# A graph-attention pass on one core: DVE adds the gathered rows for every second pair, and weighs one head of four in place of two

## The chip, the core and the metric

The kernel runs on one core of a Trainium2 chip. A core has a matrix engine (TensorE, in the profile PE, its weight loads PEld) that multiplies into PSUM, a vector engine (DVE), a scalar engine (ACT), a general engine (POOL), which here issues the gathers, and a queue engine (SP), which issues the other DMAs. They run side by side, each through its own list of instructions in order, and wait for each other on semaphores. The metric is the device time of one execution in microseconds. The kernel before takes 1870.54 us, the median of three runs (1870.22 to 1871.34).

## The reference, cut to what matters

Four graph layers run one after the other over 3125 nodes with 256 features and 53,125 edges, sorted by destination; each adds its output to `x`. The change is in the last, a GATv2 layer with 4 heads of 64:

```python
x_l = (x @ W_l.T + b_l).reshape(n, HEADS, DIMS)
x_r = (x @ W_r.T + b_r).reshape(n, HEADS, DIMS)
...                                     # every node also gets an edge to itself
s = x_l[src] + x_r[dst] + e_feat        # e_feat = edge_attr @ W_e.T
s = leaky_relu(s, 0.2)
alpha = einsum('ehc,hc->eh', s, att)
ex = exp(alpha - segment_max(alpha, dst)[dst])
out = segment_sum(ex / denom[dst] * x_l[src], dst)
```

For each edge it sums three terms, bends them, takes a dot product for each head, makes a softmax over the edges of one destination, and adds up the source rows weighed with it.

## The kernel before

The edges lie in tiles of 128 (one per partition), the nodes in 25 tiles. An *item* is one edge tile taken with one node tile that it has destinations in: 440 items. Two items are a *pair*, and the pass runs in steps, a pair in each (steps 0 to 219, then about 20 more without pairs). Four items are a *quad*, so a quad comes every two steps; 20 items (five quads) are a *group*, over which the softmax runs.

What a step s does, engine by engine (the code is written as one loop over steps for each engine, so the order in the loop's body is the order of the engine's instructions):

- POOL gathers for each item the 128 source rows of x_l, 260 columns wide (256 features and 4 columns of a linear part), into one of 44 places, `slots` (L1929; `slots` and `arena` are one memory). A place is used again when the quad that stood there was weighed by DVE (`weighed3`) and by ACT (`beside3`).
- TensorE forms the sums of the pair in two PSUM banks (`sums`): for each item three products with the destination's rows (L2002), one for the edge features (L2005), and, where DVE does not do it, one with the identity that adds the gathered rows (L2008), which as f32 is two instructions. The banks alternate between even and odd steps.
- DVE adds the gathered rows in PSUM in the other steps (`fill`, L2186), one instruction for the two items. `filled_by_dve(s)` says in which; `fills_to(s)` counts them for those that wait.
- ACT bends the sums into `soft` (`bend`, L2101 and L2102), when they are filled.
- DVE multiplies a quad of them by `att` (`scale_soft`, L2177) and reduces them to logits (`reduce_soft`, L2197). Scans and maxima over a group follow on DVE with small transposes on TensorE, then exponentials on ACT (L2132, L2133), which give the shares.
- 18 steps after its sums a quad is weighed: rows times shares into `weighted`. DVE does the first `DVE_HEADS` heads in one instruction (`weigh`, L2288); ACT does the rest with one instruction of 128x64 for each item and head (`beside`, L2147), and copies the shares beside them (`shares_beside`, L2153). `weighted` has room for two quads.
- TensorE adds up a weighed item by its one-hot matrix (`collect`, L2071), in the two steps after; DVE adds that to `acc` (`add`, L2302), and once a group rescales it (`rescale`, L2274).

On ACT an even step has the scalings first, then the bend, then the shares; an odd step has a bend. On DVE an even step has an addition, the product with `att`, an addition and at the end the weighing; an odd step has an addition, the fill if there is one, an addition and the reduction.

In steps 1 to 18 and again after step 220 TensorE also forms sums for the nodes' edges to themselves (`own_sums`, L2027 to L2030), behind `sums` of an odd step.

Of the kernel before, what the change touches and what calls it, by code (L numbers as in the profile page):

```python
# [46 lines left out]
GROUPS = ITEMS // G  # L47
ROWS = HEADS * G
TERMS = 5
DVE_HEADS = 2  # L50


PAIRS = P // EDGE_DIM
# [22 lines left out]
def build(nc, io, out):  # L76
# [51 lines left out]
    with ctx:  # L128
# [1742 lines left out]
        pair_rows = attr_parts_d.rearrange("b p c -> (b p c)").rearrange("(k g e) -> k g e", g=EDGE_TILES, e=P)  # L1871

        def filled_by_dve(s):
            return s % 4 == 3

        def fills_to(s):
            return (s + 1) // 4

        def onehots_of(q):
            return (onehot[:] if q % 4 < 2 else late_onehots)[:, q % 2 * 4:q % 2 * 4 + 4, :]  # L1880
# [35 lines left out]
        with nc.Block() as block:  # L1916
            @block.gpsimd
            def _(pool):
                for t in range(ITEMS):
                    if t >= SLOTS // 2:  # L1920
                        s = (t - SLOTS // 2) // 2
                        if filled_by_dve(s):
                            pool.wait_ge(filled3, fills_to(s))
                        else:
                            pool.wait_ge(summed3, s + 1)
                    if t >= SLOTS:
                        pool.wait_ge(weighed3, (t - SLOTS) // 4 + 1)
                        pool.wait_ge(beside3, (t - SLOTS) // 4 + 1)
                    pool.indirect_dma_start(slots[:, t % SLOTS, :], None, l3_table,  # L1929
                                            bass.IndirectOffsetOnAxis(ap=src_idx[:, t:t + 1], axis=0)  # L1930
                                            ).then_inc(rows3_in[t % (SLOTS // 2)], 16)
# [55 lines left out]
            def _(pe):  # L1987
                tiles = {}

                def sums(s):  # L1990
                    q = s // 2
                    if 2 * s % G == 0:
                        tiles[2 * s // G] = item_tiles(pe, 2 * s, G)
                    pe.wait_ge(places3_in[q % 2], 16 * (q // 2 + 1))
                    if s >= 2:
                        pe.wait_ge(bent3, s - 1)
                    for j in range(2):
                        t = 2 * s + j
                        into = bank[s % 2 * 2 + j][:, 0:L3_COLS]
                        places = place_ring[:, q % 2, 0, t % 4 * P:(t % 4 + 1) * P]  # L2000
                        for k in range(3):
                            pe.matmul(into, places, xr_parts[:, bass.ds(tiles[t // G][t % G], 1), k, :].rearrange("p a f -> p (a f)"),  # L2002
                                      start=(k == 0), stop=False)
                        pe.wait_ge(attrs3_in[t % 8], 16 * (t // 8 + 1))
                        ins = pe.matmul(into, attrs_turned[:, t // 4 % 2, t % 4, :], we_parts[:], start=False, stop=filled_by_dve(s))  # L2005
                        if not filled_by_dve(s):
                            pe.wait_ge(rows3_in[t % (SLOTS // 2)], 16 * (t // (SLOTS // 2) + 1))
                            ins = pe.matmul(into, ident[:], slots[:, t % SLOTS, :], start=False, stop=True)  # L2008
                    ins.then_inc(summed3, 1)
# [87 lines left out]
            def _(act):  # L2097
# [6 lines left out]
                def bend(s):  # L2104
                    if filled_by_dve(s):
                        act.wait_ge(filled3, fills_to(s))
                    else:
                        act.wait_ge(summed3, s + 1)
                    if s >= 4:
                        act.wait_ge(reduced3, s // 2 - 1)  # L2110
                    bend_pair(soft[:, s // 2 % 2, s % 2 * 2:s % 2 * 2 + 2, :], banks[:, s % 2 * 2:s % 2 * 2 + 2, :]).then_inc(bent3, 1)
# [24 lines left out]
                def beside(q):  # L2136
# [6 lines left out]
                    for j in range(4):  # L2143
                        t = 4 * q + j
                        for hd in range(DVE_HEADS, HEADS):
                            d = slice(hd * HEAD_DIM, (hd + 1) * HEAD_DIM)
# [23 lines left out]
            def _(dve):  # L2170
# [108 lines left out]
                def weigh(q):  # L2279
# [4 lines left out]
                    if q >= 2:  # L2284
                        dve.wait_ge(collected3, 4 * q - 4)
                    at = 4 * q % SLOTS
                    cols = DVE_HEADS * HEAD_DIM
                    dve.tensor_tensor(weighted[:, q % 2 * 4:q % 2 * 4 + 4, 0:cols].rearrange("p i (h d) -> p i h d", h=DVE_HEADS),  # L2288
                                      slots[:, at:at + 4, 0:cols].rearrange("p i (h d) -> p i h d", h=DVE_HEADS),
                                      shares3[:, g % 2, 4 * k:4 * k + 4, 0:DVE_HEADS].unsqueeze(3).broadcast_to([P, 4, DVE_HEADS, HEAD_DIM]),  # L2290
                                      ALU.mult).then_inc(weighed3, 1)
# [248 lines left out]
```

## Time and profile before

| | |
|---|---|
| median of three runs | 1870.54 us |
| the profiled execution | 1871.41 us |
| its span, first to last instruction | 1869.5 us |
| TensorE busy in the span | 1432.5 us (77%) |
| DVE | 1389.8 us (74%) |
| POOL | 1039.9 us (56%) |
| ACT | 756.6 us (40%) |

The span goes through four layers, so these shares are means over stages with other limits. The rows further down are from the last layer's pass, which lies between about 1125 and 1813 us. In a row of a timeline the first number is the start in us from the span's begin, the second the duration; brackets give how long the engine was idle before and who released it. Durations on one engine can overlap a little, since an instruction starts while the one before it ends.

### The profile page before, as it was taken

What the parts mean: (1) busy time and instruction counts of PE and PEld (TensorE: products, weight loads), DVE (VectorE), ACT (ScalarE), POOL (GpSimd) and SP (SyncE); (2) the same over time, 40 slices, a digit from 0 to 9 for tenths busy, and PEclk for the clock granted to TensorE, in tenths of its full rate; (3) what the DMA queues carried; (4) which work ended last, traced back from release to release, by engine and by line L of the source; (5) the groups of instructions that cost most, each with busy time, mean ns of one, the idle gap of its engine ahead of it and who ended that gap; (6) DMA issues with size and microseconds to landing.
All of it is one profiled execution on the core that took longest, in us unless ns stands there. A gap on an engine that the chain in (4) does not pass through costs nothing. (4 is left out here: it accounts for less than half of the span.)

```text
span 1869.5 us, 37035 instructions
## 1 busy us (share of the span) xinstructions
PE 1432.5 (77%) x8212; PEld 957.0 (51%) x8212; DVE 1389.8 (74%) x3708; ACT 756.6 (40%) x2366; POOL 1039.9 (56%) x1187
## 2 busy tenths in 40 slices
PE   1755528757777777787774688999999999999887
PEld 1644527533334333343343456677776777767642
DVE  4878877756555555555574876799999999999967
ACT  0422208541111111111143672465565655655555
POOL 3255500037777777777723707677777777777400
PEclk9555555677776788767767799999999999999995
DMA  4677710147777777777734436466767666667522
GB/s 103 191 173 191 190 45 8 43 147 228 220 230 219 223 223 219 227 220 220 216 109 88 111 94 167 127 195 191 196 191 197 193 192 192 193 189 199 146 76 87
DMA packets 329791, 311.61 MB, mean 167 GB/s; under 512 B 173044, under 2 KB 267150, under 8 KB 328741
## 3 DMA queue, kind: packets, MB, share of 16 engines
q1 hardware_dynamic: 268485, 168.81, 32.0%
q0 software_dynamic: 45328, 123.85, 23.9%
q10 hardware_dynamic: 15808, 17.04, 2.8%
q8 instruction: 64, 1.05, 0.2%
q14 instruction: 106, 0.87, 0.2%
HBM read 230.71 MB, written 78.75 MB: 166 GB/s over the span
## 5 line engine op out<-in xcount | busy, mean ns | idle before, releaser
L1929 POOL DMA_INDIRECT arena<-l_table,src_idx x440 | 465.1, 1057 | 218.0 <-issue 100.6
L1200 POOL DMA_INDIRECT arena<-gcn_table,src_idx x440 | 418.9, 952 | 295.7 <-POOLq L1065 157.4
L1305 PE MATMUL banks<-arena,onehot 128*128 128x272 f32 x880 | 374.1, 555 | 149.9 <-DVE onehot L1316 53.0
L1351 DVE TENSOR_TENSOR acc<-acc,banks 128x272 f32 x440 | 192.7, 438 | 224.2 <-PE banks L1305 218.9
L1305 PEld LDWEIGHTS banks<-arena,onehot 128*128 128x128 f32 x880 | 195.2, 254 | 299.8 <-issue 108.0
L2101 ACT ACTIVATE x<-banks 128x512 f32<-128x512 f32 (+1 forms) x233 | 138.1, 593 | 274.9 <-PE banks L2008 132.5
L1259 ACT ACTIVATE place_ring<-banks,ones 128x512 bf16<-128x512 f32 x110 | 75.6, 687 | 426.7 <-PE banks L1291 425.5
L2002 PE MATMUL banks<-xr_parts,place_ring 128*128 x1320 | 219.9, 276 | 15.6 <-DMA place_ring<-places_d 8.0
L2147 ACT ACTIVATE x<-arena,wbuf 128x64 f32<-128x64 f32 x880 | 222.3, 341 | 2.3 <-PE banks L2071 1.5
L2302 DVE TENSOR_TENSOR acc<-acc,banks 128x264 f32 x440 | 185.1, 421 | 26.5 <-DVE acc L2302 14.4
L2008 PE MATMUL banks<-arena,ident 128*128 128x260 f32 x660 | 200.1, 385 | 0.0
L2002 PEld LDWEIGHTS banks<-xr_parts,place_ring 128*128 128x128 bf16 x1320 | 125.5, 98 | 79.3 <-issue 25.0
L2177 DVE TENSOR_TENSOR x<-x,tile_col 128x1040 f32<-128x1040 f32 (+2 forms) x123 | 144.9, 1178 | 19.4 <-ACT x L2102 19.4
L1316 DVE TENSOR_SCALAR onehot<-iota_b,place_cols 128x128 f32<-128x128 bf16 x440 | 136.3, 310 | 29.1 <-issue 9.0
L2071 PE MATMUL banks<-x,onehot 128*128 128x264 f32 x448 | 125.1, 400 | 18.9 <-issue 9.8
L834 PE MATMUL banks<-node_parts,place_ring 128*128 128x50 bf16 x1320 | 86.1, 215 | 68.5 <-DVE place_ring L862 66.6
L2197 DVE TENSOR_REDUCE wbuf<-x 128x16 f32<-128x1040 f32 x110 | 135.1, 1228 | 0.1
L2071 PE MATMUL banks<-x 128*128 128x264 f32 x432 | 118.2, 394 | 14.3 <-issue 10.1
L2005 PE MATMUL banks<-we_parts,place_ring 128*128 128x260 bf16 x440 | 120.5, 274 | 0.0
L834 PEld LDWEIGHTS banks<-node_parts,place_ring 128*128 128x128 bf16 x1320 | 71.0, 114 | 79.8 <-issue 45.4
L2071 PEld LDWEIGHTS banks<-x,onehot 128*128 128x128 f32 x448 | 80.9, 192 | 44.4 <-issue 33.0
L2008 PEld LDWEIGHTS banks<-arena,ident 128*128 128x128 f32 x660 | 100.0, 191 | 5.2
(394 smaller groups left out, 2352.2 us busy)
## 6 DMA issues: line engine op xcount, KB each, us to landing
onehots_d<-onehot SPq DMA_DIRECT2D x110, 256.0 KB, 2.6
onehot<-onehots_d SPq DMA_DIRECT2D x56, 256.0 KB
acc<-src_rows_d SPq DMA_DIRECT2D x110, 128.0 KB, 3.7
acc<-dst_rows_d SPq DMA_DIRECT2D x110, 128.0 KB, 4.2
places_d<-place_ring SPq DMA_DIRECT2D x110, 128.0 KB, 3.4
place_ring<-places_d SPq DMA_DIRECT2D x110, 128.0 KB
place_ring<-attr_parts_d SPq DMA_DIRECT2D x440, 32.0 KB
x<-onehots_d SPq DMA_DIRECT2D x54, 256.0 KB
```

Of the source, the lines that this page charges most:

```text
L834: pe.matmul(bank[slot][:, u * VALS:(u + 1) * VALS], place_ring[:, slot, 0, e], node_parts[:, part, :], start=(part == 0), stop=(part == 2))
L1200: pool.indirect_dma_start(g_ring[:, t % RING, 0:FEAT], None, gcn_table, bass.IndirectOffsetOnAxis(ap=src_idx[:, t:t + 1], axis=0)).then_in ...
L1305: pe.matmul(bank[u % ACC_BANKS][:, 0:GCN_COLS], onehot[:, u, :], g_ring[:, u, :], start=True, stop=True).then_inc(summed1, 1)
L1351: dve.tensor_tensor(into, into, bank[t % ACC_BANKS][:, 0:GCN_COLS], ALU.add).then_inc(added1, 1)
L1929: pool.indirect_dma_start(slots[:, t % SLOTS, :], None, l3_table, bass.IndirectOffsetOnAxis(ap=src_idx[:, t:t + 1], axis=0)).then_inc(rows ...
L2002: pe.matmul(into, places, xr_parts[:, bass.ds(tiles[t // G][t % G], 1), k, :].rearrange("p a f -> p (a f)"), start=(k == 0), stop=False)
L2008: ins = pe.matmul(into, ident[:], slots[:, t % SLOTS, :], start=False, stop=True)
L2071: pe.matmul(bank[5 + t % 3][:, 0:OUT_COLS], onehots_of(q)[:, t % 4, :], weighted[:, t % 8, :], start=True, stop=True).then_inc(collected3, 1)
L2101: act.activation(into[:, :, :, 0:HEAD_DIM], sums[:, :, 0:FEAT].rearrange("p i (h d) -> p i h d", h=HEADS), ACT.Relu)
L2147: act.activation(weighted[:, t % 8, d], slots[:, t % SLOTS, d], ACT.Identity, scale=shares3[:, g % 2, 4 * k + j, hd:hd + 1])
L2177: return dve.tensor_tensor(rows, rows, att_cols.unsqueeze(1).broadcast_to([P, n, L3_COLS]), ALU.mult)
L2302: dve.tensor_tensor(into, into, bank[5 + t % 3][:, 0:OUT_COLS], ALU.add).then_inc(added3, 1)
```

## The change

`DVE_HEADS` goes from 2 to 1: DVE weighs one head (128x256 for a quad instead of 128x512), ACT three (12 instructions for a quad instead of 8). `filled_by_dve` becomes true for every odd step instead of every fourth: DVE fills 110 pairs instead of 55, TensorE issues the identity products for 220 items instead of 330, and ACT's bends and POOL's gathers wait for the fill in these steps instead of for TensorE's sums.

```diff
-DVE_HEADS = 2
+DVE_HEADS = 1
...
         def filled_by_dve(s):
-            return s % 4 == 3
+            return s % 2 == 1
 
         def fills_to(s):
-            return (s + 1) // 4
+            return (s + 1) // 2
```

On DVE, in the middle of the pass, behind a weighing (L2288) of an even step and up to the next step's product with `att` (L2177), before, in an odd step without a fill (rows marked ISA compute an address):

```order
L2288 TENSOR_TENSOR x<-arena,wbuf 128x4x128
L2302 ISA
L2302 TENSOR_TENSOR acc<-acc,banks 128x264
L2302 ISA
L2302 TENSOR_TENSOR acc<-acc,banks 128x264
L2197 TENSOR_REDUCE wbuf<-x 128x4x4
L2302 ISA
L2302 TENSOR_TENSOR acc<-acc,banks 128x264
L2177 TENSOR_TENSOR x<-x,tile_col 128x1040
```

and the same place of the changed kernel:

```order
L2288 TENSOR_TENSOR x<-arena,wbuf 128x4x64
L2302 ISA
L2302 TENSOR_TENSOR acc<-acc,banks 128x264
L2186 TENSOR_TENSOR banks<-banks,arena 128x2x260
L2302 ISA
L2302 TENSOR_TENSOR acc<-acc,banks 128x264
L2197 TENSOR_REDUCE wbuf<-x 128x4x4
L2302 ISA
L2302 TENSOR_TENSOR acc<-acc,banks 128x264
L2177 TENSOR_TENSOR x<-x,tile_col 128x1040
```

The weighing is half as wide, and a fill stands between the two additions of the odd step.

On ACT, one quad behind the first exponentials (L2147 scalings, L2101 and L2102 a bend, L2153 the shares), before:

```order
L2147 ACTIVATE x<-arena,wbuf 128x64 x8
L2101 ACTIVATE x<-banks 128x8x64
L2102 COPY x<-banks 128x8
L2153 COPY x<-wbuf 128x4x8
L2101 ACTIVATE x<-banks 128x8x64
L2102 COPY x<-banks 128x8
```

and in the changed kernel:

```order
L2147 ACTIVATE x<-arena,wbuf 128x64 x12
L2101 ACTIVATE x<-banks 128x8x64
L2102 COPY x<-banks 128x8
L2153 COPY x<-wbuf 128x4x8
L2101 ACTIVATE x<-banks 128x8x64
L2102 COPY x<-banks 128x8
```

Four scalings more stand ahead of the even step's bend; the order is the same. POOL's and SP's lists are unchanged.

## Rows read from the trace of the kernel before

**Rows 1.** Windows of the pass; columns: stretch, length, busy us (x instructions) per engine, clock, DMA

```profile
1125.00:1180.00 55.00, 52.67 (x321) 37.45 (x322) 34.68 (x38) 16.41 (x52) 43.12 (x40) 0.95 0.61 168
1180.00:1755.00 575.00, 540.14 (x3282) 408.02 (x3281) 538.36 (x1102) 341.12 (x1341) 417.86 (x398) 1.00 0.68 189
```

**Rows 2.** DVE's groups from 1217.2 to 1758.1; columns: busy, mean ns, idle before, releaser

```profile
L2302 DVE TENSOR_TENSOR acc<-acc,banks 128x264 f32 x380 | 159.6, 420 | 11.2 <-DVE acc L2302 9.9
...
L2288 DVE TENSOR_TENSOR x<-arena,wbuf 128x512 f32<-128x512 f32 x95 | 64.0, 673 | 0.0
L2186 DVE TENSOR_TENSOR banks<-banks,arena 128x520 f32<-128x520 f32 x48 | 33.6, 699 | 4.6 <-PE banks L2005 3.5
L2274 DVE TENSOR_TENSOR acc<-acc,factor 128x256 f32 x19 | 8.1, 426 | 8.5 <-issue 8.5
```

**Rows 3.** Waits, same stretch; columns: who for whom, us in total, times, longest

```profile
DVE banks L2186 <- PE banks L2005: 3.5, 10, 0.4
```

**Rows 4.** TensorE's timeline at 1160; columns: start, us, engine, line, what

```profile
1159.94 0.49 PE L2002 MATMUL banks<-xr_parts,place_ring 128*128 x3
...
1160.83 0.50 PE L2002 MATMUL banks<-xr_parts,place_ring 128*128 x3
...
1161.93 0.50 PE L2002 MATMUL banks<-xr_parts,place_ring 128*128 x3
...
1162.82 0.50 PE L2027 MATMUL banks<-xr_parts,ident_b 128*128 128x260 bf16 x3
...
1166.29 0.49 PE L2002 MATMUL banks<-xr_parts,place_ring 128*128 x3
```

**Rows 5.** DVE's timeline at 1228 and 1234, [idle before <- releaser] last

```profile
1227.98 0.68 DVE L2288 TENSOR_TENSOR x<-arena,wbuf 128x512 f32<-128x512 f32 x1
1228.58 0.42 DVE L2302 TENSOR_TENSOR acc<-acc,banks 128x264 f32 x1
1228.92 0.70 DVE L2186 TENSOR_TENSOR banks<-banks,arena 128x520 f32<-128x520 f32 x1
1229.53 0.42 DVE L2302 TENSOR_TENSOR acc<-acc,banks 128x264 f32 x1
...
1233.75 0.42 DVE L2302 TENSOR_TENSOR acc<-acc,banks 128x264 f32 x1
1234.39 0.43 DVE L2302 TENSOR_TENSOR acc<-acc,banks 128x264 f32 x1 [0.21 <-DVE acc L2302]
```

**Rows 6.** The page's costliest groups: ACT's scalings in the whole span

```profile
L2147 ACT ACTIVATE x<-arena,wbuf 128x64 f32<-128x64 f32 x880 | 222.3, 341 | 2.3 <-PE banks L2071 1.5
```

**Rows 7.** TensorE's timeline at the first collection

```profile
1193.12 1.13 PE L2071 MATMUL banks<-x,onehot 128*128 128x264 f32 x4 [2.42 <-ACT x L2153]
1194.93 0.83 PE L2002 MATMUL banks<-xr_parts,place_ring 128*128 x3 [0.68 <-issue]
...
1196.64 0.86 PE L2002 MATMUL banks<-xr_parts,place_ring 128*128 x3
```

**Rows 8.** ACT's timeline at 1230, behind the fill of 1228.92

```profile
1229.65 0.60 ACT L2101 ACTIVATE x<-banks 128x512 f32<-128x512 f32 x1 [1.77 <-DVE banks L2186]
...
1230.19 2.02 ACT L2147 ACTIVATE x<-arena,wbuf 128x64 f32<-128x64 f32 x8
...
1232.63 0.23 ACT L2153 COPY x<-wbuf 128x32 f32<-128x32 f32 x1
```

**Rows 9.** TensorE's timeline at 1227: two collections

```profile
1226.92 1.05 PE L2071 MATMUL banks<-x,onehot 128*128 128x264 f32 x4
1227.81 0.50 PE L2002 MATMUL banks<-xr_parts,place_ring 128*128 x3
```

**Rows 10.** POOL's groups from 1217.2 to 1758.1

```profile
L1929 POOL DMA_INDIRECT arena<-l_table,src_idx x381 | 400.5, 1051 | 141.6 <-issue 84.4 <-DVE x L2288 33.6 <-PE banks L2008 12.7
```

**Rows 11.** Windows of 10 us with TensorE's granted clock (PEclk)

```profile
1190.00:1200.00 10.00, 6.91 (x33) 4.92 (x31) 5.79 (x11) 6.08 (x25) 4.28 (x4) 0.83 0.36 94
...
1270.00:1280.00 10.00, 9.00 (x58) 7.05 (x58) 9.89 (x23) 6.20 (x25) 6.91 (x8) 1.00 0.68 195
```

## The prediction

> **What bounds the kernel now.** I read the stages first. The attention pass begins near 1125 us. In its first 55 us TensorE is busy for 52.67 and DVE for 34.68; in the 575 us after that TensorE is at 540.14 (94%), DVE at 538.36 (94%), POOL at 417.86 and ACT at 341.12 [rows 1]. So the pass has two regimes, and shares alone do not say which of TensorE and DVE is the limit in the second. The waits do. I take the stretch from 1217.2 to 1758.1 us, 540.9 us long, from one weighing on DVE to another; 95 weighings stand in it, one for each quad of items, so a quad costs 5.69 us there. In it DVE's additions into `acc` wait 9.9 us for the addition before them, on DVE itself, its rescaling 8.5 us for its own register load, and only the fills wait for another engine: 3.5 us for TensorE, 10 times in 48 [rows 2, 3]. DVE is the bound of this stretch. In the first one (steps 0 to 18, hardly a weighing yet) it is TensorE: one item follows the last without a gap [rows 4].
>
> **What the change does to DVE in the long stretch.** What counts in a row of instructions is the distance from start to start, some 0.08 us less than the duration that the row gives. A weighing of 128x512 is followed by an addition 0.60 us later (1227.98 to 1228.58), an addition of 128x264 by the fill 0.34 later [rows 5]. The new weighing has 128x256, which the trace shows for the same kind of product (the rescaling, 426 ns against the weighing's 673) [rows 2]; less 0.08 that is 0.34. Each weighing saves 0.26, 95 of them 24.7 us.
>
> Of the odd steps, half had a fill and half did not. Without one, the two additions stand 0.64 apart, 0.21 of it waiting one for the other (1233.75 to 1234.39); with one the distances are 0.34 and 0.61, together 0.95 [rows 5]. So a new fill costs 0.31, not its own 0.70: it stands where DVE waited. In the stretch there are 47 new ones, 14.6 us. Net of both: -10.1 us.
>
> The bounds: the new weighing takes no less than 0.26, its 256 columns at the slope between the two distances above (0.26 us for 248 columns), and no more than the 0.60 of now; for 95 that spans -32 to 0. I take 0.34, since that width was measured. A new fill costs 0.31 where its sums are there, and 0.4 more if it waits like the longest of the stretch [rows 3]: 14.6 to 33 us for 47. I take the low end, because TensorE gets lighter. By the Trainium skill (Perfetto Trace Analysis, Optimizing Scalar/DVE Operations) a DVE operation has some 60 ns of access overhead on SBUF and 125 ns on PSUM; as an estimate from that page and 0.96 columns a ns the fill would hold DVE for 0.67 us rather than 0.61, and the net would be about -8 us. The measured distance of 0.61 decides.
>
> **TensorE.** A pair that DVE fills has no identity products: an item with them takes 0.89 us (1159.94 to 1160.83), two without take 0.89 together (1161.93 to 1162.82) [rows 4]. That is 0.88 us for each new fill. In steps 0 to 18 five are new (1, 5, 9, 13 and 17), TensorE is the limit there and DVE idle for over a third of the time: -4.4 us. The cover of these fills is TensorE's work on own nodes behind each odd step, 3.5 us (1162.82 to 1166.29) [rows 4]; without it each would cost its 0.70 and the bend behind it. In the long stretch the 47 take 41 us from TensorE, which falls from 94% to some 89% of a shorter stretch. That is off the path but for the 3.5 us that fills waited for it: between 0 and -3.5, and I take -1.8.
>
> **ACT.** 4 more scalings per quad; eight take 2.02 us and one 341 ns, so in a row they stand 0.24 apart: 0.96 us per quad, 105 us in all [rows 6, 8]. In the long stretch they stand in ACT's idle time, 234 of 575 us [rows 1]. Twice they are on the path. At the start TensorE waits 2.42 us for ACT before the first collection [rows 7]: +1.0. At the end the last quads run from ACT through TensorE to DVE with no other work between: from -0.5 (two shorter weighings alone) to +2 (two quads of 0.96), and I take +0.5.
>
> **Sum.** -4.4 + 1.0 - 10.1 - 1.8 + 0.5 = -14.8. The profiled span would be 1854.7 and its execution 1.9 more; that execution stands 0.9 above the median of the runs, so 1855.7, say 1856 us.
>
> **Why DVE stays the bound.** The new order closes a ring, and the forecast rests on its length. After the change every odd step goes: fill (DVE), bend, scalings of a quad, bend, shares copy (ACT), two collections, two items with identity products, two collections, two items without (TensorE), and then the fill two odd steps on. From a fill's start at 1228.92 to the end of the shares copy at 1232.86 it is 3.94 us with 8 scalings [rows 5, 8], so 4.9 with 12. On TensorE two collections take 0.89 us (1226.92 to 1227.81) [rows 9], the items 1.78 and 0.89 [rows 4]: 4.45, with some 0.3 of latency 4.8. The ring is 9.7 us for two quads. DVE needs 2 x 5.69 = 11.4 for two quads now and 11.1 after. Two quads with as little of a group's own work as the one in rows 5 would be 9.8 (4.83 from 1228.92 to 1233.75, less 0.26, plus 0.34, twice); the others carry the group's scans, maxima and rescaling. So DVE is longer than the ring by 0.1 at the worst and by 1.4 on the mean, and should hardly wait.
>
> **Rivals.**
> - TensorE late for the fills. If each of the 95 costs 0.12 more than I count, 11.4 us of the gain go and 1867 remains. For it: fills wait 10 times of 48 already, and the ring's slack is thin in some places. Against it: TensorE gets 41 us lighter. 12%.
> - POOL becomes the limit. its 381 gathers are busy for 400.5 us of the 540.9 and it issues for 84.4, so it needs at least 485, and more in so far as its other pauses hold issue too [rows 10]; in the middle, 513, the stretch can shrink by 28 at most. That does not bind at -12, but buffers come free with ACT's copy, now 0.3 us after DVE's weighing (4.9 behind the fill's start against 4.6), and a gather that starts late is not caught up fast. If half of DVE's gain goes there: 1862. 8%.
> - Slower: the ring becomes the bound. If each of ACT's instructions must end before the next begins, 12 scalings take 4.1 us instead of 3.0, and bends and copies 0.5 more: 9.7 + 1.6 = 11.3; the group's exponentials, of which I show no row, put some 0.3 on it as an estimate from one scaling. The point from which it decides is 11.4. At 11.6 the stretch gets 0.2 x 47.5 = 10 us longer and DVE's saving is worth nothing: 1870.5 - 4.4 + 1.5 + 10 = 1878. For it: ACT now bends behind DVE in all odd steps, and its slack of 1.77 us before such a bend [rows 8] halves. Against it: the eight scalings in 2.02 us, which overlap. 8%.
> - Slower by the clock. TensorE's granted clock is 1.00 in the pass also where it is busy for 9.00 of 10 us, and 0.83 in the one piece where it waited 2.42 us [rows 7, 11]; an item then took 1.71 us (1194.93 to 1196.64) instead of 0.89. With 11% idle in gaps that the ring keeps well under that wait I expect 1.00. If one quad in five ran at 1.2 GHz, TensorE would need some 4.7 us more in each of 19 groups, of which its idle 3 us hide a part: +32, about 1888. 4%. The Trainium skill (TensorE: Matmul & The Clock Gate, Part 1: The HAM clock gate) says that idle time takes the clock to half; the trace agrees for the 2.42 us wait.
> - The gain is lost in part elsewhere, such as ACT's start and end at their upper bounds and a weighing that saves only half: 1867 to 1870. 4%.
>
> The forecast holds 64%, with 1848 to 1863 as its own range. To hold 8 in 10 the range goes up to 1867.5, which takes in POOL's case and the late fills, and down to 1847 for a weighing cheaper than I take and all of the 3.5 us back. A measurement of this kernel can tell about 0.2%, 3.7 us, so faster is below 1866.8: that is the forecast, POOL's case and most of the late fills, 81%. The rest of these and the last case give 9% for no change, and the two slower ones, less a little, 10%.
>
> **What would show it.** In the changed profile: L2288 at about 425 ns; 110 fills of 700 ns with hardly a wait for TensorE; no 0.21 us wait between additions in the odd steps up to the last fill; 440 identity passes instead of 660, and the steps up to the first weighing about 4 us shorter; 1320 scalings of 341 ns; ACT's wait for a fill about 1 us instead of 2; the clock at 1.00. The 95 quads should take 527 to 531 us. I am wrong if the fills or the product with `att` wait by more than 10 us in all for TensorE or ACT, if rows are waited for, or if L2288 stays near 600.

## The result: 0.2% slower, where 0.8% faster was forecast

| | before | changed |
|---|---|---|
| median of 20 runs each, same chip | 1871.36 us | 1876.18 us (1872.27 to 1881.52) |
| ratio, 95% interval | | 1.0022 [1.0013, 1.0031] |
| span of the profiled execution | 1869.5 us | 1874.6 us |

1876.18 us lies outside the range of 1847 to 1867.5. To see where it came from I cut both profiled spans at the same events, taken from the timelines (the first and last of these cuts as rows below):

| stretch | before | changed | difference | forecast |
|---|---|---|---|---|
| start to the pass's first product (L2002) | 1127.04 | 1128.91 | +1.9 | 0 |
| to the first weighing (L2288) | 63.33 | 59.99 | -3.3 | -4.4 |
| to the fifth weighing | 26.87 | 27.86 | +1.0 | +1.0 |
| to the hundredth, 95 quads | 540.89 | 548.51 | **+7.6** | **-11.9** |
| to the last | 51.02 | 48.83 | -2.2 | +0.5 (with the end) |
| to the end | 60.35 | 60.50 | +0.1 | |

The first line is work ahead of the change; in this place two executions differ by more than that (1123.5 to 1128.9 us in the first six kernels profiled). The second and third came as forecast. The miss is the long stretch, 19.5 us from its forecast.

TensorE's first product and DVE's first weighing, before:

```profile
1127.04 0.83 PE L2002 MATMUL banks<-xr_parts,place_ring 128*128 x3 [7.73 <-DMA place_ring<-places_d]
1190.37 0.68 DVE L2288 TENSOR_TENSOR x<-arena,wbuf 128x512 f32<-128x512 f32 x1
```

and after:

```profile
1128.91 0.83 PE L2002 MATMUL banks<-xr_parts,place_ring 128*128 x3 [8.25 <-DMA place_ring<-places_d]
1188.90 0.42 DVE L2288 TENSOR_TENSOR x<-arena,wbuf 128x256 f32<-128x256 f32 x1
```

The long stretch after, as a window (columns as in [rows 1]) from the fifth weighing to the hundredth:

```profile
1216.76:1765.27 548.51, 481.15 (x2907) 353.19 (x2907) 513.03 (x1105) 409.20 (x1653) 417.39 (x380) 1.00 0.68 190
```

TensorE's busy time is far below the length, since it issues fewer identity products, but DVE's 513 us of work lie in 548.5: DVE is no longer full. DVE's groups in the stretch, which answer to [rows 2], show where it stands idle:

```profile
L2302 DVE TENSOR_TENSOR acc<-acc,banks 128x264 f32 x380 | 158.2, 416 | 2.7 <-PE banks L2071 1.6
...
L2186 DVE TENSOR_TENSOR banks<-banks,arena 128x520 f32<-128x520 f32 x95 | 66.3, 698 | 20.9 <-PE banks L2005 20.2 <-DMA arena<-l_table,src_idx 0.7
L2288 DVE TENSOR_TENSOR x<-arena,wbuf 128x256 f32<-128x256 f32 x96 | 38.9, 405 | 0.0
L2274 DVE TENSOR_TENSOR acc<-acc,factor 128x256 f32 x19 | 8.2, 429 | 8.5 <-issue 8.5
```

The arithmetic is what the forecast said: a weighing of 405 ns, 95 fills of 698 ns, the additions' waits for each other gone (9.9 us of the 11.2 before; 2.7 are left, none of this kind). But the fills wait for TensorE 20.2 us, not 3.5 [rows 3]. Who waits for whom in the stretch (who for whom, us, times, longest), DVE first and then TensorE:

```profile
DVE banks L2186 <- PE banks L2005: 20.2, 37, 0.8
...
PE banks L2071 <- DVE x L2288: 22.2, 19, 1.2
PE banks L2071 <- ACT x L2153: 16.4, 19, 0.9
PE banks L2002 <- issue: 15.2, 19, 0.9
```

The count says it: 19 groups end in the stretch, TensorE's three longest waits come 19 times each, and DVE's 37 times, two for a group but for one. They stand at the turn of the group, where the weighing goes from one group to the next. DVE's timeline there:

```profile
1216.76 0.40 DVE L2288 TENSOR_TENSOR x<-arena,wbuf 128x256 f32<-128x256 f32 x1
...
1217.43 0.69 DVE L2186 TENSOR_TENSOR banks<-banks,arena 128x520 f32<-128x520 f32 x1
...
1222.58 0.71 DVE L2186 TENSOR_TENSOR banks<-banks,arena 128x520 f32<-128x520 f32 x1 [0.34 <-PE banks L2005]
...
1225.21 0.43 DVE L2274 TENSOR_TENSOR acc<-acc,factor 128x256 f32 x1 [0.45 <-issue]
...
1229.06 0.71 DVE L2186 TENSOR_TENSOR banks<-banks,arena 128x520 f32<-128x520 f32 x1 [0.71 <-PE banks L2005]
```

ACT's, behind the fill of 1217.43:

```profile
1218.15 0.60 ACT L2101 ACTIVATE x<-banks 128x512 f32<-128x512 f32 x1 [2.17 <-DVE banks L2186]
...
1219.02 0.26 ACT L2132 ACTIVATE factor<-banks,hi_col 128x4 f32<-128x4 f32 x1 [0.21 <-PE banks L2060]
1219.19 0.31 ACT L2133 ACTIVATE wbuf<-banks 128x80 f32<-128x80 f32 x1
1219.53 2.98 ACT L2147 ACTIVATE x<-arena,wbuf 128x64 f32<-128x64 f32 x12
...
1222.93 0.22 ACT L2153 COPY x<-wbuf 128x32 f32<-128x32 f32 x1
```

and TensorE's: the collections that wait for the weighing of 1216.76, the last transpose ahead of the exponentials, the last sums for the fill of 1222.58, then from the collections that wait for the shares copy to the sums for the fill of 1229.06:

```profile
1217.26 1.13 PE L2071 MATMUL banks<-x,onehot 128*128 128x264 f32 x4 [1.17 <-DVE x L2288]
...
1218.75 0.23 PE L2060 MATMUL banks<-ident,wbuf 80*128 80x80 f32 x1
...
1222.27 0.27 PE L2005 MATMUL banks<-we_parts,place_ring 128*128 128x260 bf16 x1
1223.40 1.13 PE L2071 MATMUL banks<-x,onehot 128*128 128x264 f32 x4 [0.86 <-ACT x L2153]
1225.28 0.53 PE L2002 MATMUL banks<-xr_parts,place_ring 128*128 x3 [0.75 <-issue]
...
1227.08 1.05 PE L2071 MATMUL banks<-x,onehot 128*128 128x264 f32 x4
1227.97 0.50 PE L2002 MATMUL banks<-xr_parts,place_ring 128*128 x3
```

Read in order of time, this is the ring of the forecast (a loop of waits from DVE over ACT and TensorE back to DVE), from the fill at 1217.43 to the one at 1229.06: 11.63 us for two quads, not 9.7. To the end of the shares copy (1223.15) it is 5.72 us instead of 4.9: the group's two exponentials (0.51) and ACT's wait for the transposed weights (0.21) stand between bend and scalings. From there to the fill it is 5.91 instead of 4.8: collections to the next items take 1.88 us, not 0.89, since TensorE stands free for 0.75 with no one to wait for ("issue"). In that place its instruction list has the reading of the next group's 20 tile numbers into registers (`item_tiles` in `sums`). DVE's own row between the two fills is 11.63 - 0.34 - 0.71 = 10.58 us, so it loses to the ring once a group, some 1.05 us, 19 times.

Both waits begin in the same place. ACT's exponentials are let go by TensorE's transpose (L2060) and not by the fill's own bend, and the transpose stands behind collections that waited 1.17 us for the weighing of 1216.76, which stands behind the group's maxima on DVE. From these collections TensorE has no gap up to the sums of 1222.27, so the smaller wait, 0.34 us, comes on this way, which doesn't go through the scalings; the larger one, 0.71 us, comes on the way over exponentials, scalings, shares and reading.

That the larger wait comes of it is a theory, T: a ring that is long only at a group's turn, with the reading and the twelve scalings on it. The rival ways to lose 20 us were ACT or TensorE late everywhere, or something that the two edits bring each by itself.

### The profile page after: what moved, and what is told of

It reads as the page before. It is cut to its first block and busy times, and to the rows that moved or that the text cites. A ratio compares the mean times of both kernels' runs of the same rounds, so it can differ in the third digit from the quotient of the medians.

```text
span 1874.6 us, 37145 instructions
## 1 busy us (share of the span) xinstructions
PE 1390.4 (74%) x7992; PEld 922.7 (49%) x7992; DVE 1387.6 (74%) x3763; ACT 857.3 (46%) x2806; POOL 1058.4 (56%) x1187
## 5 line engine op out<-in xcount | busy, mean ns | idle before, releaser
L1929 POOL DMA_INDIRECT arena<-l_table,src_idx x440 | 480.6, 1092 | 205.5 <-issue 103.2
L1305 PE MATMUL banks<-arena,onehot 128*128 128x272 f32 x880 | 370.2, 555 | 153.0 <-DVE onehot L1316 60.5
L2147 ACT ACTIVATE x<-arena,wbuf 128x64 f32<-128x64 f32 x1320 | 327.3, 340 | 0.7
L2002 PE MATMUL banks<-xr_parts,place_ring 128*128 x1320 | 216.5, 277 | 23.5 <-issue 15.2
L2101 ACT ACTIVATE x<-banks 128x512 f32<-128x512 f32 (+1 forms) x233 | 137.5, 590 | 198.0 <-DVE banks L2186 142.4
L2002 PEld LDWEIGHTS banks<-xr_parts,place_ring 128*128 128x128 bf16 x1320 | 125.7, 98 | 80.4 <-issue 32.7
L1316 DVE TENSOR_SCALAR onehot<-iota_b,place_cols 128x128 f32<-128x128 bf16 x440 | 135.6, 309 | 28.8 <-issue 9.9
L2177 DVE TENSOR_TENSOR x<-x,tile_col 128x1040 f32<-128x1040 f32 (+2 forms) x123 | 144.1, 1172 | 8.3 <-ACT x L2102 7.1
L2008 PE MATMUL banks<-arena,ident 128*128 128x260 f32 x440 | 135.1, 389 | 0.0
L2071 PEld LDWEIGHTS banks<-x 128*128 128x128 f32 x432 | 75.3, 189 | 56.5 <-issue 47.2
```

What stands on the lines that cost most here:

```text
L1305: pe.matmul(bank[u % ACC_BANKS][:, 0:GCN_COLS], onehot[:, u, :], g_ring[:, u, :], start=True, stop=True).then_inc(summed1, 1)
L1316: dve.tensor_scalar(onehot[:, t % RING, :], iota_b[:], dst_col[:, t:t + 1], None, ALU.is_equal).then_inc(onehot1, 1)
L2071: pe.matmul(bank[5 + t % 3][:, 0:OUT_COLS], onehots_of(q)[:, t % 4, :], weighted[:, t % 8, :], start=True, stop=True).then_inc(collected3, 1)
L2101: act.activation(into[:, :, :, 0:HEAD_DIM], sums[:, :, 0:FEAT].rearrange("p i (h d) -> p i h d", h=HEADS), ACT.Relu)
L2147: act.activation(weighted[:, t % 8, d], slots[:, t % SLOTS, d], ACT.Identity, scale=shares3[:, g % 2, 4 * k + j, hd:hd + 1])
L2177: return dve.tensor_tensor(rows, rows, att_cols.unsqueeze(1).broadcast_to([P, n, L3_COLS]), ALU.mult)
```

## The experiments

Each was run beside the kernel before; the ratio is to before, with its 95% interval. "Stretch" is the same 95 quads of one profiled execution, from the fifth weighing to the hundredth, and "group" what the timelines show between every fifth weighing in most groups.

| kernel | ratio | stretch, us | group, us |
|---|---|---|---|
| before | 1 | 540.89 | 28.3 to 28.7 |
| changed | 1.0022 [1.0013, 1.0031] | 548.51 | 28.8 |
| a_weigh_only | 1.003 [1.0014, 1.0046] | 545.89 | 28.5 and 29.0 |
| b_fill_only | 1.0089 [1.0059, 1.0119] | 554.06 | 29.0 |
| c_early_numbers | 0.9932 [0.9916, 0.9948] | 532.67 | 27.9 |
| d_turn_two_heads | 0.993 [0.9918, 0.9943] | 531.03 | 27.9 |
| k_before_early | 0.9975 [0.9963, 0.9986] | 538.18 | 28.2 to 28.5 |
| e_weigh_first | 1.0017 [1.0002, 1.0032] | 547.46 | 28.7 |
| g_both | 0.9917 [0.9902, 0.9931] | 531.66 | 27.85 |
| j_both_two_fifths | 0.9959 [0.9943, 0.9974] | 537.22 | 28.2 |
| m_weigh_only_early | 0.9929 [0.9914, 0.9945] | 528.65 | 27.5 and 28.0 |
| u_split | 0.9955 [0.994, 0.997] | 538.89 | 28.1 |
| t_split_turn | 0.9939 [0.9922, 0.9956] | 536.65 | 28.1 |
| v_two_readings | 1.0375 [1.0353, 1.0397] | 615.30 | 31.8 and 33.0 |
| w_dve_early | 0.9898 [0.9882, 0.9915] | 530.66 | 27.8 |
| x_dve_early_turn | 0.9868 [0.9847, 0.9889] | 525.91 | 27.4 |

### Each edit alone

a_weigh_only, against the changed kernel:

```diff
-            return s % 2 == 1
+            return s % 4 == 3
...
-            return (s + 1) // 2
+            return (s + 1) // 4
```

> DVE weighs one head, ACT three, and DVE fills one pair in four as before. Theory T (the turn of a group): the changed kernel's loss stands in two fills per group that wait for TensorE, 0.34 and 0.72 us, where the ring of fill, ACT, TensorE and next fill also holds the group's exponentials and TensorE's loading of tile numbers. By T the lighter weighing is worth its 0.26 us in every quad when fewer fills close the ring: the 95 quads take 520 to 528 us instead of 548.5, the time is near 1855. Rival R2 (ACT's four more scalings are what makes everything late): no better than before, 1871 or more, with waits of DVE for ACT or TensorE of 20 us as now.

1874.55 us: T's 1855 missed, and R2's number held. DVE's waits in its stretch:

```profile
DVE banks L2186 <- PE banks L2005: 21.9, 28, 0.9
DVE acc L2302 <- PE banks L2071: 10.2, 22, 0.7
```

Both are for TensorE, which keeps its identity products (513.54 us busy of 545.89) and stands free for 14.2 us at the reading in the same 19 places. With a lighter DVE, TensorE sets the pace there, which T had left out (m_weigh_only_early, below, tests this).

b_fill_only, against the changed kernel:

```diff
-DVE_HEADS = 1
+DVE_HEADS = 2
```

> DVE fills every second pair, and weighs two heads as before. T: ACT's part of the ring is 0.96 us shorter, so the later wait of each group (0.72) goes; the earlier one, which does not run over ACT, may stay at 0.1 to 0.3; DVE has 14.6 us more of its own work in 95 quads than the kernel before: 553 to 561 us, time 1879 to 1885. Rival R1 (the new fills wait because TensorE is late for every fill of that place, whatever ACT does): the 20 us of waits stay, 572 us, time near 1897.

As expected: DVE's fills wait 1.6 us in all, DVE is full, and the stretch is 13.2 us longer. Without DVE's waits for TensorE (3.5 us before, 3.3 here, of which all stand in two groups of 30.65 us) it is 13.4 longer, near the forecast's 14.6 for 47 fills. So of the two edits it is ACT's third head that brings the waits of the fills: 21.9 us in a_weigh_only, 1.6 here.

### The ring at the turn

c_early_numbers moves the reading ahead of the collections, behind the sums of the step before, so that it is done when they are let go:

```diff
-                    if 2 * s % G == 0:
-                        tiles[2 * s // G] = item_tiles(pe, 2 * s, G)
+                    if s == 0:
+                        tiles[0] = item_tiles(pe, 0, G)
...
                         sums(s)
+                        if 2 * (s + 1) % G == 0 and s + 1 < PAIR_STEPS:
+                            tiles[2 * (s + 1) // G] = item_tiles(pe, 2 * (s + 1), G)
```

> The changed kernel, with TensorE's loading of the next group's tile numbers moved from behind the two collections of a group's last step to ahead of them, where TensorE would wait for ACT anyway. T: 0.75 us of the ring goes, the wait of 0.72 us at the second fill behind a group's turn falls to near 0, the first (0.34) stays: 95 quads 548.5 - 13 = 535 us, time near 1862. R1 and R2: the loading is not on the path, fill waits stay at 20 us, time near 1875.

d_turn_two_heads leaves the reading and takes four of twelve scalings off the ring:

```diff
+        def heads_by_dve(q):
+            return 2 if q % GQ == 0 else DVE_HEADS
...
-                        for hd in range(DVE_HEADS, HEADS):
+                        for hd in range(heads_by_dve(q), HEADS):
...
-                    cols = DVE_HEADS * HEAD_DIM
+                    cols = heads_by_dve(q) * HEAD_DIM
```

> The changed kernel, but in the first quad of each group, the one behind the exponentials, DVE weighs two heads and ACT two. T: ACT's shares are there 0.96 us earlier in the only place where TensorE waits for them, so the wait of 0.72 us goes; DVE pays 0.26 us for each of 22 quads: 95 quads 540 us, time near 1867. R1: the waits stay and DVE pays 6 us: 1881.

DVE's waits for TensorE in the stretch, c and then d:

```profile
DVE banks L2188 <- PE banks L2005: 6.7, 20, 0.4
```

```profile
DVE banks L2189 <- PE banks L2008: 0.3, 1, 0.3
```

Either edit, one on TensorE and one on ACT, takes the wait of 0.71 us away, and they give 15.8 and 17.5 us of the stretch back. Two cuts in one ring doing the same is what T says, and the rivals of either, 1875 and 1881 us, fall; with c falls R2, by which the reading is not on the path. Both kernels, at 1855.6 and 1853.9 us, are faster than T's 1862 and 1867. In c the other wait, 0.34 us a group, stays. In d it went too, which I had not expected: DVE's second head, 0.27 us, stands there in its place.

k_before_early is the same move of the reading in the kernel before.

> The kernel before, with TensorE's reading of 20 tile numbers moved in front of the wait of the collections, as in c_early_numbers. Theory T (the reading costs only where TensorE then goes on to work that is already due; in before it stood free once, for 0.7 us, and the additions of DVE waited 3.5 us in all): the long stretch of 95 quads stays within 3 us of its 540.9 us, and the time within 3 us of before. Rival R1 (the reading holds TensorE up by 0.75 to 0.9 us per group in any version of this pass, hidden or not from the profile's waits): 19 x 0.8 = 15 us faster, as c_early_numbers was 20 us faster than the changed kernel.

The stretch is 2.7 us shorter, the time some 4 us: a little more than T allowed, far from R1. So the reading cost before about a fifth of what it costs after the change (2.7 of 15.8 us in the stretch). But it did not stand free only once, as the expectation has it. The kernel before at two turns, ACT's shares copy and TensorE's collections and next item:

```profile
1222.73 0.22 ACT L2153 COPY x<-wbuf 128x32 f32<-128x32 f32 x1
1224.01 1.05 PE L2071 MATMUL banks<-x,onehot 128*128 128x264 f32 x4
1225.08 0.57 PE L2002 MATMUL banks<-xr_parts,place_ring 128*128 x3
...
1251.04 0.22 ACT L2153 COPY x<-wbuf 128x32 f32<-128x32 f32 x1
1251.51 1.13 PE L2071 MATMUL banks<-x 128*128 128x264 f32 x4
1253.38 0.62 PE L2002 MATMUL banks<-xr_parts,place_ring 128*128 x3 [0.75 <-ACT x L2102]
```

In 10 of the 19 turns TensorE still had products to do while the reading went on, as at 1224; in the other 9 it stood free for some 0.75 us, 6.8 us in all. The profile puts these down to a bend of ACT, but in k_before_early they are gone with the reading moved. From the end of the shares copy to the next item it is 2.12 to 2.16 us in all 19 turns of before, 2.13 to 2.28 in the changed kernel and 2.12 to 2.15 in d_turn_two_heads, however much TensorE had to do. So the reading's end goes by the copy, for which the collections ahead of it wait, and a backlog only hides it. That it cost little in before, where DVE is the bound and the items are not waited for, fits this; no run varies it alone.

n_double_load was to double the reading.

> The changed kernel, with TensorE's reading of 20 tile numbers issued a second time at the same place (the second set is used by nothing). Theory T (the whole of a reading lies on the ring of the group's turn; the first is partly covered by the four products issued ahead of it, the second by nothing): DVE's reading in front of its rescaling ends 1.7 us after the reduction ahead of it began, TensorE's 1.9 us after its collections were let go, so a group grows by 1.6 to 1.9 us to some 30.5 us and the time by 33 to 42 us. Rival R1 (a reading costs what stood free, 0.75 us): 16 us slower than the changed kernel. Rival R2 (the reading is not on the path and c_early_numbers gained by something else): no more than 5 us slower.

It measured 1.0013 [1.0001, 1.0026], 28.8 us a group: its waits are those of the changed kernel (20.5 us for the fills, 15.5 us of issue in 19 places), as if the second reading, which nothing uses, were not carried out. That it is missing from the built program is inferred, not shown; the run says nothing on T. v_two_readings takes half of the numbers from each reading, so that both stay:

```diff
                         tiles[2 * s // G] = item_tiles(pe, 2 * s, G)
+                        again = item_tiles(pe, 2 * s, G)
+                        tiles[2 * s // G] = list(tiles[2 * s // G][:G // 2]) + list(again[G // 2:])
```

> The changed kernel, with TensorE reading its 20 tile numbers twice at the same place, the first ten taken from one reading and the last ten from the other, so that both are carried out. Theory T (a reading holds up what is queued behind it until it has ended, and lies whole on the ring of the group's turn; one takes some 1.7 to 1.9 us): a group grows by 1.6 to 1.9 us to some 30.5 us, the time by 33 to 42 us, ratio to before 1.019 to 1.024. Rival R1 (a reading runs on beside its engine, and only the first product that uses its number waits for it, so that two overlap): a group 28.7 to 29.0 us, no more than 6 us slower than the changed kernel. Rival R2 (a reading costs what stood free, 0.75 us): 29.5 us a group, 16 us slower.

The stretch is 66.8 us longer than the changed kernel's, well over T's 33 to 42. TensorE's timeline at a turn:

```profile
1252.12 1.13 PE L2073 MATMUL banks<-x 128*128 128x264 f32 x4 [0.86 <-ACT x L2155]
1255.58 0.83 PE L2004 MATMUL banks<-xr_parts,place_ring 128*128 x3 [2.33 <-issue]
```

The collections are let go at the same place, and the free time behind them grows, in the 19 groups from 15.2 to 42.4 us (2.33 us here, 2.17 at the least): 1.43 us a group for the second reading. That is under T's 1.6 to 1.9, but no overlap (R1), and twice R2's 0.75. Most of the rest is another thing, seen in windows (clock: third number from the right):

```profile
1252.12:1253.25 1.13, 1.13 (x4) 0.62 (x4) 1.13 (x2) 1.13 (x5) 0.60 (x1) 1.00 0.68 187
1253.25:1255.58 2.33, 0.00 (x0) 0.01 (x1) 1.84 (x5) 2.30 (x10) 1.72 (x3) 0.72 0.53 131
1255.58:1259.02 3.44, 3.44 (x13) 2.50 (x13) 1.14 (x3) 0.00 (x0) 2.23 (x2) 0.50 0.69 201
```

In the 2.33 us of idleness TensorE's granted clock falls from 2.4 to 1.2 GHz, and the two items behind take 3.44 us instead of 1.80 (1225.28 to 1227.08 in the changed kernel). Here the clock is still at 0.65 in the 2.98 us behind them; at the turns of 1222 and 1285 it is back at 1.00 by then, and these two groups take 31.7 and 31.8 us where this one takes 33.0. That is the forecast's clock rival, which does not act at the changed kernel's own waits of 0.75 to 1.17 us (its clock is 1.00 in the stretch).

### What is left

e_weigh_first moves the weighing ahead of the group's maxima, behind which it stands once a group (DVE's timeline above, 1216.76):

```diff
+                    for q in quads_at(s, 18):
+                        weigh(q)
                     for g in groups_at(s, 11):
                         mask(g)
```

(and takes the same two lines from the end of the step).

> The changed kernel, with DVE's weighing of a quad moved from the end of the step to in front of the group's maxima, masks and scans (it then starts 1.75 us earlier in one step of ten). Theory T (the two waits of a group are two rings: the one of 0.34 us goes through the weighing behind the maxima, the one of 0.71 us from addition 17 over exponentials, twelve scalings, shares and the tile numbers to addition 21, 11.6 us, and does not pass through addition 19): the first wait goes, and the second grows by as much, to about 1.05 us; a group stays at 28.7 to 28.8 us and the time within 2 us of the changed kernel. Rival R1 (the two waits are separate losses): 0.34 x 19 = 6.5 us faster than the changed kernel, 28.4 us a group.

The time and the group are T's, but not by the way that I gave: the first wait did not go, it fell from 0.34 to 0.28, and the second grew to 0.80. g_both has this and c's edit.

> The changed kernel with both edits: tile numbers read in front of the wait, and the weighing in front of the maxima. Theory T (with the reading out of the long ring, the short ring through the weighing is what is left: 0.34 us a group in c_early_numbers): a group goes from 27.9 to 27.6 us, DVE has no wait above 0.2 us for TensorE, and the time is 4 to 7 us under c_early_numbers (beside it on another chip: ratio to before about 0.990). Rival R1 (something else sets 27.9, such as DVE's own work or the gathers of POOL): as c_early_numbers, ratio 0.993.

27.85 us a group, and 0.28 us left of the wait: T's account of this smaller wait is wrong, and R1 nearer (the ratio, 0.9917, lies between the two; the stretch is 1.0 us shorter than c's). TensorE's timeline in g_both, at the collections in question:

```profile
1236.70 0.68 PE L2071 MATMUL banks<-x,onehot 128*128 128x264 f32 x2 [0.19 <-ACT x L2155]
1238.12 0.68 PE L2071 MATMUL banks<-x,onehot 128*128 128x264 f32 x2 [0.73 <-DVE acc L2304]
```

Two collections now go early, and the next two wait for DVE's addition, which reads the buffers that they need; that addition stands behind the same maxima. The short ring goes through both.

j_both_two_fifths gives one fill in five back to TensorE, on top of g_both:

```diff
-            return s % 2 == 1
+            return s % 2 == 1 and s % 10 != 1
...
-            return (s + 1) // 2
+            return (s + 1) // 2 - (s + 9) // 10
```

> As g_both, with one of the five additions of a group given back to TensorE (no addition in DVE at the steps s with s % 10 = 1, whose addition was the late one). Theory T (DVE is the bound of g_both, and TensorE is not yet): DVE loses 0.61 us a group and TensorE gains 0.88 us on its 25.2 busy and 2.8 idle; a group goes from 27.6 to 27.0 us, 11 us under g_both. Rival R1 (TensorE's order, with its waits for scalings and weighings that stay, has no room for 0.88 more): a group of 27.9 us or more, not faster than g_both.

R1: slower than g_both by 0.4 us a group. A fill given back saves DVE 0.31 and not the 0.61 that I wrote, since the additions wait 0.21 for each other again (4.0 us, 19 times), and the next fill, at s % 10 = 3, then waits for TensorE, mostly by 0.45 to 0.61 us (15.9 us in all with the smaller wait, 5.5 in g_both).

m_weigh_only_early is a_weigh_only with c's edit.

> a_weigh_only (one head weighed by DVE, additions of rows in DVE in one pair of four) with TensorE's tile numbers read in front of the wait. Theory T (in a_weigh_only TensorE itself is the bound: its additions of rows stayed, and the reading stands free for 0.75 us a group there): a group goes from 28.7 to 27.9 us, 14 us under a_weigh_only, ratio to before about 0.9955. Rival R1 (there the ring of the scalings is the bound, and not the reading): 28.5 us a group or more, ratio above 0.999.

The stretch fell by 17.2 us: T. With the reading out of the way, ACT's third head alone gives as much as both edits together in c (0.9929 and 0.9932), so the new fills bring nothing there.

u_split turns to DVE's own 0.45 us ahead of its rescaling, 8.5 us in all [rows 2]. There DVE reads the same 20 numbers. It is c with that reading split:

```diff
+                    for g in groups_at(s, 18):
+                        if g >= 1:
+                            tiles[g] = list(item_tiles(dve, g * G, G // 2))
                     for q in quads_at(s, 20):
                         add(4 * q + 1)
...
+                    for g in groups_at(s, 19):
+                        if g >= 1:
+                            tiles[g] += list(item_tiles(dve, g * G + G // 2, G // 2))
                     for g in groups_at(s, 19):
                         if g >= 1:
                             rescale(g)
```

> c_early_numbers, with DVE's own reading of 20 tile numbers, in front of its rescaling, split into two readings of 10: one behind the scaling of the step ahead (1.22 us of work), one behind the reduction (1.23 us). Theory T (DVE's idle 0.45 us a group ahead of the rescaling, which the profile puts down to issue, is that reading; half of it fits under either instruction, but of what it gives back the ring of the turn, some 10.65 us, takes 0.2 to 0.3): the 0.45 us goes, a wait of addition 21 for TensorE of 0.1 to 0.3 us comes, a group of 27.6 us, 5 us under c_early_numbers, ratio to before 0.990 to 0.991. Rival R1 (the 0.45 us is something else, such as the wait for the factor): 27.9 us, ratio 0.993.

t_split_turn adds d's edit.

> u_split with the two heads of d_turn_two_heads at a group's first quad, which shortens the ring of the turn by about 1 us. Theory T: DVE alone is the bound but for a few tenths, a group of 27.5 us, 8 us under c_early_numbers, ratio to before about 0.989. Rival R1 (DVE's 0.27 us for the second head outweigh what the shorter ring gives): as u_split or slower.

Both expectations fell: 28.1 us a group in either, more than in c. DVE's timeline in u_split, at the rescaling:

```profile
1241.34 1.23 DVE L2199 TENSOR_REDUCE wbuf<-x 128x16 f32<-128x1040 f32 x1
1243.23 0.43 DVE L2276 TENSOR_TENSOR acc<-acc,factor 128x256 f32 x1 [0.67 <-issue]
```

A reading of 10 numbers leaves 0.67 us free where one of 20 left 0.45: half of the numbers did not make it shorter. Why it got longer is not shown. The half that stood behind the scaling left nothing free. w_dve_early moves it whole to there:

```diff
                     for q in quads_at(s, 2):
                         scale_soft(q)
+                    for g in groups_at(s, 18):
+                        if g >= 1:
+                            tiles[g] = item_tiles(dve, g * G, G)
```

> c_early_numbers, with DVE's reading of 20 tile numbers moved as a whole from in front of its rescaling to behind the scaling of the step ahead (with 1.2 us of scaling, an addition, a weighing and more between it and its first use); u_split, where ten of them stayed in front of the rescaling, kept 0.67 us free there. Theory T (what stands free ahead of the rescaling is the time from the reading to its first use, whatever the count): DVE's 0.45 us a group goes and, unless the ring of the turn takes it, a group goes from 27.9 to 27.5 us; with 0.2 us taken by the ring 27.6 to 27.7 us; 4 to 8 us under c_early_numbers, ratio to before 0.989 to 0.991. Rival R1 (the idle time moves with the reading): 27.9 us, ratio 0.993, with idle time put down to issue behind the scaling.

x_dve_early_turn adds d's edit.

> w_dve_early with the two heads of d_turn_two_heads at a group's first quad, whose scalings in ACT are then 8 and not 12. Theory T (the ring of the turn, not DVE's own work, is what keeps w_dve_early from 27.5 us): a group of 27.4 to 27.5 us, ratio to before 0.988 to 0.990. Rival R1 (DVE's own work is the bound of w_dve_early, and the second head costs it 0.27 us a group): 5 us slower than w_dve_early.

In w the free time went from the rescaling and came up nowhere as issue, but the fills wait longer for TensorE than in c (6.7 us), more than I gave it:

```profile
DVE banks L2188 <- PE banks L2005: 11.5, 35, 0.3
```

in x, with a shorter ring, hardly:

```profile
DVE banks L2191 <- PE banks L2008: 2.1, 3, 0.9
```

A group takes 27.8 us in w and 27.4 in x. So with a faster DVE the ring bounds w, and DVE bounds x: T for both, w a little above its 27.7, and x clear of R1. x_dve_early_turn is the best version found: 1845.01 us against 1869.40 us for before on the same chip.

## Why the prediction was wrong, step by step

- **The weighings and the new fills (-10.1)** held. The fills' idle time aside (4.6 to 20.9 us, +16.3), the stretch changed by 7.6 - 16.3 = -8.7 us, and 1.6 us of the difference is one wait of an addition for a collection. L2288 at 405 ns and L2186 at 698 are near the 425 and 700 that I took. (The sum beside them for 0.67 us a fill has a slip: 47 times 0.06 is 2.8 us, so the net would be about -7, not -8.)
- **The first steps (-4.4) and ACT's scalings at the start (+1.0)** held at -3.3 and +1.0; **the end (+0.5)** came out better, -2.0 (-2.2 up to the last weighing).
- **The fills' wait for TensorE (-1.8) is the step that failed.** It measured +16.7 (3.5 to 20.2 us), and is most of the 19.5 us by which the stretch missed; more than 10 us of such waits was the forecast's own sign of being wrong. "Because TensorE gets lighter" was the wrong reason to take the low end: TensorE's load did fall, from 509.84 to 481.15 us in the stretch, but a fill does not wait for TensorE's mean load, it waits for the way that leads to its sums. At a group's turn there are two: about 0.71 us a group over ACT's scalings and the reading, 13.5 us in 19, and 0.34 us over TensorE alone, 6.5 us.
- **"Why DVE stays the bound"** gave the first of them, a ring of 9.7 us, and a DVE that is longer by 0.1 to 1.4 us. I built the ring from an ordinary quad's rows, compared it with DVE's row at its shortest and on the mean, and never laid both over the turn of a group. The second way is not in the forecast. At the turn the ring is 11.63 us: +0.51 for the exponentials and +0.21 for what they wait for, +1.0 for the reading, and 0.2 of starts; DVE's row there is 10.58. The reading did stand in my rows: 0.68 us of issue behind a collection that had waited [rows 7], which the forecast gives no price, and DVE's 8.5 us [rows 2], which I even named a register load.
- **The rivals.** The first, TensorE late for the fills (12%, 1867 us), names the wait, the ring's thin places for it, and 11.4 us where 16.7 came. The nearest in time is the ring as the bound (8%, 1878 us; measured 1876). It is the right ring, but its size is luck: it has the ring longer by 0.2 us in each of 47.5 rounds, by ACT's latencies, while it is longer by 1.05 us at 19 turns, the twelve scalings took 2.98 us, as the forecast had them, and only its exponentials are among what was missing. POOL's and the gathers' case did not come (0.7 us of waits for rows), nor the clock's at 1.00.
- **With the ring cut, the forecast's sum comes out nearly.** The stretch is 532.67 us (c) or 531.03 (d), where I had written 527 to 531, and the ratios 0.9932 and 0.993 stand beside the 0.992 that I forecast. Part of this is the cut itself: it gives the kernel before 2.7 us too, so c against k_before_early is worth 5.5 us of the stretch.

What stays open: how to remove the smaller wait, 0.34 us a group. The rows show its way, from the maxima over the weighing, or with the weighing moved (g_both) over the addition behind them, to TensorE's collections and on to the sums; a kernel that moves the maxima was not tried.

## What to carry to other kernels

When work goes from a full engine to an idle one, lay the ring that the move closes over the one place in the period where every periodic extra falls together, and compare both sides there, not on the mean. A register reading behind a semaphore wait in an engine's list lies on the way of what that wait is for, whether or not the profile shows the engine idle: here it kept the next item 2.13 us behind the shares copy before and after the change. It costs when that way becomes the longest one; so move such readings ahead of the wait in the same edit that makes it longer. Waits that come as often as the groups name the place by their count alone.

## What the runs showed of the hardware

- From the end of the shares copy to the first product that needs the tile numbers read behind it, it took 2.12 to 2.16 us at all 19 turns of before, with or without a backlog on TensorE.
- A reading of 20 tile numbers on TensorE, issued behind another, left 1.43 us a group more free (42.4 against 15.2 us in 19 groups, v_two_readings). Moved ahead of the wait, it took the next item from 2.13 to 1.22 us behind the shares copy (c_early_numbers, copy's end 1246.26, item 1247.48). On DVE ten numbers left 0.22 us more idle than twenty (u_split).
- TensorE's clock stayed at 1.00 through waits of 0.75 to 1.17 us a group (changed kernel), and fell to the 1.2 GHz level within one of 2.33 us, after which three products took 0.83 us in place of 0.53 (v_two_readings). The two items behind took 1.64 us more by that, somewhat more than the second reading itself.
